# Mixture products taken from the gated x beside the gating, with mean and rstd applied after them

### Which function is being tuned?

```python
# x: (8, 100, 2048); _layernorm: (x - mean) / sqrt(var + eps) over the 2048 features
x = x + _L0_xattn_ref(_layernorm(x), ctx_4096, ...)      # attention
x = x + _L0_ffn_ref(_layernorm(x), W, b, A, B, ...)      # feed-forward
x = x + _L1_xattn_ref(_layernorm(x), ctx_4096, ...)      # channel gate
x = x + _L1_ffn_ref(_layernorm(x), A, B, Wr, br)         # mixture

def _L1_xattn_ref(x, channel_map, conv_w, bn_gamma, bn_beta):
    ...                                # mask: the 60 largest of the 100 tokens, per feature and batch
    crucial_features = crucial_channels * x
    subcrucial_features = (1.0 - crucial_channels) * x
    ...                                # max and mean over the 100 tokens of either, per feature and batch
    A_S1 = _norm_active(_conv1d(crucial_x, conv_w), bn_gamma, bn_beta)      # one factor per batch and feature
    A_S2 = _norm_active(_conv1d(subcrucial_x, conv_w), bn_gamma, bn_beta)
    return crucial_features * A_S1 + subcrucial_features * A_S2

def _L1_ffn_ref(x, A, B, Wr, br):      # A: (8, 16, 2048), B: (8, 2048, 16), Wr: (8, 2048)
    router_logits = jnp.einsum('bsd,hd->bsh', x, Wr) + br
    scores = H * jax.nn.softmax(router_logits, axis=-1)
    low = jnp.einsum('bsd,hrd->bshr', x, A)
    out = jnp.einsum('bshr,hor,bsh->bso', low, B, scores)
    return SCALING * out
```

### What was edited?

The last LayerNorm is no longer applied to x. A block's gated x is split into its float16 pair as soon as it stands: ScalarE copies it and GpSimd subtracts, both inside the gating loop. TensorE takes the low-rank product and the router's product of that pair, block by block in the same loop; the layout of `y` becomes block, part, token. Mean and rstd follow afterwards: the weights' sums over the features are made on TensorE ahead of the gating (`mix_sum`, `route_sum`), the token mean times that sum is taken off the products, and rstd enters the router's logits and, through the scores, the low-rank values. rstd is not spread over the partitions any more.

Three of the eight batches' gates of every block move from ScalarE to VectorE (a multiplication and an addition over 300 tokens, by factors copied to PSUM). In the pooling, one of four channel sums of every two blocks moves from ScalarE to VectorE. Router weights are loaded and split earlier, and so are the mixture's: `weight_lo` of the first lies in the last feed-forward blocks, of the second behind the first two blocks' features.

```diff
@@ -102,7 +102,7 @@
 
         (x,), _ = row(region_x, ("x", [P, J, NT], F32))
 
-        (y,), _ = row(region_y, ("y", [P, 2, J, NT], F16))
+        (y,), _ = row(region_y, ("y", [P, J, 2, NT], F16))
         (yf,), at_sel = row(region_y, ("yf", [P, J, NT], F32))
         (sel_rank,), at_sel = row(at_sel, ("sel_rank", [P, NR], F32))
         assert at_sel <= region_c
...
@@ -301,6 +308,7 @@
         V_BANK = [0, 1, 2, 3, 0, 1, 0]
         K_BANK = [2, 0, 2]
         HI_LO = ((0, 0), (0, 1), (1, 0))
+        SHARE = 5
 
         def lo_part(b, j):
 
...
@@ -708,14 +720,15 @@
                     pool.wait_ge(yt_ready, 2 * J + 2 * i + par + 1)
                     pool.wait_ge(sf_ready, 2 * i + par + 1)
                     pool.wait_ge(map_done, 4 * i + par + 1)
-                    pool.wait_ge(avg_done, 4 * i + par + 1)
+                    pool.wait_ge(avg_done, 3 * i + par + 1)
                     pool.sem_inc(pool_passed, 1)
                     nc.gpsimd.tensor_tensor(yt[:, par, :], blk(mask, 2 * i + par),
                                             blk(yf, 2 * i + par), ALU.mult).then_inc(cf_ready, 1)
                 for par in range(2):
                     pool.wait_ge(cf_ready, 2 * i + par + 1)
                     pool.wait_ge(map_done, 4 * i + par + 3)
-                    pool.wait_ge(avg_done, 4 * i + par + 3)
+                    if par == 0:
+                        pool.wait_ge(avg_done, 3 * i + 3)
                     pool.sem_inc(pool_passed, 1)
                     nc.gpsimd.tensor_tensor(sq[:, par, :], blk(yf, 2 * i + par), yt[:, par, :],
                                             ALU.subtract).then_inc(sf_ready, 1)
...
@@ -723,7 +736,9 @@
             with pool.Fori(0, J) as m:
                 pool.wait_ge(x3_ready, m + 1)
                 add_sum(3, m, acc_s)
-            low_parts(2 * J, yt)
+                pool.wait_ge(yhi_ready, 2 * J + m + 1)
+                pool.sem_inc(pool_passed, 1)
+                nc.gpsimd.tensor_tensor(part(y, m, 1), blk(x, m), part(y, m, 0), ALU.subtract).then_inc(ylo_ready, 1)
 
 
         @block.scalar
...
@@ -937,6 +952,8 @@
 
             nc.scalar.activation(up16[NR + 32:NR + 33, 0, :], up32[NR + 32:NR + 33, :], ACT.Copy, scale=WS)\
                 .then_inc(up_hi, 1)
+            act.wait_ge(wr_loaded, 16)
+            nc.scalar.activation(wr16[:, 0, :, :], wr32[:, :, :], ACT.Copy, scale=WS).then_inc(wr_hi, 1)
             split_y(1, J, yt)
             split_f(1, 1)
             split_f(2, 0)
...
@@ -951,25 +968,27 @@
                 squares(2, ACC4 + 1, m, m % 2)
                 if m == J - 4:
                     split_f(J - 1, 1)
+                if m == J - 2:
+                    act.wait_ge(main_done, J - 1)
+                    split_w(N_L, 0, 3, 0)
             std(2)
-            for n in range(2):
-                split_w(N_L + n, n, 3, ACC5)
+            split_w(N_L + 1, 1, 3, ACC5)
             def channel_sum(kind, par, m):
 
-                part = (yt, sq)[kind]
+                src = (yt, sq)[kind]
                 for b in range(NB):
                     h = b // 4
-                    place = (acc[:, h, :], (stp, pvo)[h][:, :], spill[:, 0, h, :], spill[:, 1, h, :])[2 * kind + par]
+                    place = (acc[:, h, :], (stp, pvo)[h][:, :], spill[:, 0, h, :])[2 * kind + par]
                     bank = place[:, b % 4 * NQ:(b % 4 + 1) * NQ]
-                    ins = nc.scalar.activation(bank, part[:, par, b * NQ:(b + 1) * NQ], ACT.Copy,
+                    ins = nc.scalar.activation(bank, src[:, par, b * NQ:(b + 1) * NQ], ACT.Copy,
                                                accum_out=maps[:, 1, kind, bass.ds(m + 1, 1), b:b + 1].rearrange("p o b -> p (o b)"))
                 return ins
 
             act.wait_ge(map_zero, 1)
             with act.Fori(0, J // 2) as i:
                 for kind, ready in enumerate((cf_ready, sf_ready)):
-                    for par in range(2):
-                        act.wait_ge(avg_done, 4 * i + 2 * kind + par + 1)
+                    for par in range(2 - kind):
+                        act.wait_ge(avg_done, 3 * i + 2 * kind + par + 1)
                         act.wait_ge(ready, 2 * i + par + 1 + 2 * kind)
                         channel_sum(kind, par, 2 * i + par).then_inc(avg_done, 1)
             act.wait_ge(bn_var, 1)
...
@@ -980,7 +999,7 @@
 
                 act.wait_ge(gated, m + 1)
                 one = slice(m, m + 1) if isinstance(m, int) else bass.ds(m, 1)
-                for b in range(NB):
+                for b in range(SHARE):
                     step, base = (att[:, kind, one, b:b + 1].rearrange("p o b -> p (o b)") for kind in range(2))
                     ins = nc.scalar.activation(yt[:, par, b * NQ:(b + 1) * NQ], blk(mask, m)[:, b * NQ:(b + 1) * NQ],
                                                ACT.Identity, scale=step, bias=base)
...
@@ -989,6 +1008,7 @@
             def square_gated(m, par):
                 act.wait_ge(x3_ready, m + 1)
                 square(3, m, par, sq)
+                nc.scalar.activation(part(y, m, 0), blk(x, m), ACT.Copy).then_inc(yhi_ready, 1)
 
             act.wait_ge(att_ready, 1)
             for par in range(2):
...
@@ -1000,10 +1020,7 @@
             for par in range(2):
                 square_gated(J - 2 + par, par)
             std(3)
-            act.wait_ge(up_loaded, 64)
-            nc.scalar.activation(wr16[:, 0, :, :], wr32[:, :, :], ACT.Copy, scale=WS).then_inc(up_hi, 1)
-            split_y(3, 2 * J, yt)
-            act.wait_ge(route_step, 3)
+            act.wait_ge(route_step, 6)
             nc.scalar.activation(re[0:NQ, :, :], rt[0:NQ, :, :], ACT.Exp).then_inc(route_exp, 1)
             act.wait_ge(low_ready, 2)
             nc.scalar.activation(lows16[:, 0, :], lows[:, :], ACT.Copy).then_inc(lowhi_ready, 1)
...
@@ -1021,6 +1037,11 @@
                         mm = nc.tensor.matmul(pvo[0:NQ, k * NB + b:k * NB + b + 1], src[:, b * NQ:(b + 1) * NQ],
                                               ones32[:, 0:1], start=True, stop=True)
                 mm.then_inc(stat_ready, 1)
+
+            def stats(u, acc_s, acc_q):
+
+                pe.wait_ge(eps_set, 2)
+                token_sums(u, acc_s, acc_q)
                 if u == 0:
                     pe.wait_ge(const_loaded, CONSTS)
                 pe.wait_ge(tok_mean, u + 1)
...
@@ -1336,17 +1357,43 @@
                     .then_inc(bn_total, 1)
 
 
-            stats(3, ln[3][0], ln[3][1])
-            pe.wait_ge(w_lo, N_L + 2)
-            product(0, w16[3][:, 0], y, J, y_ready(2)).then_inc(acc_done, 1)
-            pe.wait_ge(up_lo, 3)
-            product(2, wr16, y, J, rows=EH).then_inc(acc_done, 1)
+            mixa = w16[3][:, 0]
+            pe.wait_ge(w_lo, N_L + 1)
+            pe.wait_ge(wr_lo, 1)
+            pe.wait_ge(avg_done, 3 * J // 2 + 3)
+            for j in range(J):
+                for l in range(2):
+                    nc.tensor.matmul(pvo[:, 0:1], mixa[:, l, j, :], ones16[:, 0:1],
+                                     start=(j == 0 and l == 0), stop=(j == J - 1 and l == 1))
+            for l in range(2):
+                mm = nc.tensor.matmul(acc[0:NQ, 3, 0:J * EH], ones16[:, 0:NQ], wr16[:, l, :, :].rearrange("p j o -> p (j o)"),
+                                      start=(l == 0), stop=(l == 1))
+            mm.then_inc(mix_summed, 1)
+
+
+            pe.wait_ge(sums_kept, 2)
+            for j in range(J):
+                pe.wait_ge(ylo_ready, 2 * J + j + 1)
+                for l in range(2):
+                    for r in range(2 - l):
+                        for h in range(2):
+                            last = j == J - 1 and l == 1
+                            low = nc.tensor.matmul(acc[:, h, 0:NH_TOK], mixa[:, l, j, :], y[:, j, r, half(h)],
+                                                   start=(j == 0 and l == 0 and r == 0), stop=last)
+                            mm = nc.tensor.matmul(acc[0:EH, 2 + h, 0:NH_TOK], wr16[:, l, j, :], y[:, j, r, half(h)],
+                                                  start=(j == 0 and l == 0 and r == 0), stop=last)
+            low.then_inc(acc_done, 1)
+            mm.then_inc(acc_done, 1)
+            token_sums(3, ln[3][0], ln[3][1])
+            pe.wait_ge(tok_mean, 4)
+            spread_tokens(0, sco, 0).then_inc(mean_spread, 1)
             pe.wait_ge(acc_evac, ACC5 + 2)
             for b in range(NB):
-                mm = nc.tensor.transpose(pvo[0:NQ, b * EH:(b + 1) * EH], logit[0:EH, b * NQ:(b + 1) * NQ],
+                mm = nc.tensor.transpose(stp[0:NQ, b * EH:(b + 1) * EH], logit[0:EH, b * NQ:(b + 1) * NQ],
                                          ident32[0:EH, 0:EH])
             mm.then_inc(head_turned, 1)
-            pe.wait_ge(route_step, 7)
+            pe.wait_ge(route_step, 11)
+            pe.wait_ge(acc_evac, ACC5 + 3)
             for b in range(NB):
                 at = (b % 4) * NQ
```

(99 more changed lines are left out.)

3 lines of the change are left out of this document (1 added, 2 removed).

### What does the profiler show before the change?

How to read it: one execution, slowest core, us unless ns; L and a number is a source line. 1 busy time by engine, 2 the same in 40 slices (tenths; PEclk the granted TensorE clock), 3 DMA queues, 4 the chain that set the end, 5 groups by cost and what they waited for, 6 DMA issues and landing times.

```text
span 2371.6 us, 33914 instructions
## 1 busy us (share of the span) xinstructions
PE 2032.2 (86%) x11770; PEld 1190.0 (50%) x11770; DVE 1645.4 (69%) x4310; ACT 723.3 (30%) x1575; POOL 694.1 (29%) x566
## 2 busy tenths in 40 slices
PE   2899699999999999999999999897978999950057
PEld 2455355555555555555555555454554555540033
DVE  4878677887978878888698687793555422246783
ACT  3311313223223232232322322332332111138840
POOL 5400012324234242243332422121314110136450
PEclk9999899999999999999999999998988999975578
DMA  5153644224233252343332422553330211100002
GB/s 234 74 220 123 190 135 133 80 64 137 67 79 120 69 142 65 74 127 82 97 94 60 115 73 52 206 191 106 119 115 18 111 69 53 71 0 0 0 3 111
DMA packets 137154, 229.86 MB, mean 97 GB/s; under 512 B 69250, under 2 KB 89986, under 8 KB 132226
## 3 DMA queue, kind: packets, MB, share of 16 engines
q1 hardware_dynamic: 132420, 220.04, 29.9%
q0 software_dynamic: 4608, 8.20, 1.4%
HBM read 191.89 MB, written 26.21 MB: 92 GB/s over the span
## 4 chain that ended last, share of the span: by engine, by line
PE 73%; DVE 12%; ACT 5%; POOL 3%; issue 3%; DMA 2%; ACTq 0%; DVEq 0%; POOLq 0%; SPq 0%
PE acc L1047 18%; PE acc L1088 16%; PE acc L1101 11%; PE acc L1202 8%; PE acc L1113 5%; PE stp L1160 4%; PE pvo L1175 4%; DVE over L1499 4%; PE sco L1140 2%; POOL y L615 2%; POOL acc_s L606 2%; ACT spill L964 1%; PE sco L1186 1%; PE pvo L1021 1%; DMA w<-wkv 1%
## 5 line engine op out<-in xcount | busy, mean ns | idle before, releaser
L1499 DVE TENSOR_SCALAR_CACHE_REDUCE over<-t,best 128x622 f16<-128x622 f32 x640 | 521.6, 852 | 0.9
L1047 PE MATMUL acc<-y,w 128*128 128x400 f16 x2784 | 485.8, 336 | 30.0 <-POOL y L615 28.9
L1088 PE MATMUL acc<-c,wkv 128*128 128x411 f16 x2304 | 429.5, 340 | 20.9 <-DMA c<-latent_split 20.9
L636 POOL TENSOR_TENSOR p<-p,p 128x400 f16<-128x400 f32 (+1 forms) x224 | 218.2, 974 | 674.4 <-ACT p L842 673.9
L1047 PEld LDWEIGHTS acc<-y,w 128*128 128x128 f16 x2784 | 271.8, 99 | 241.2 <-POOL y L615 33.0
L1101 PE MATMUL acc<-wkv,c 128*128 128x384 f16 (+1 forms) x1920 | 345.8, 333 | 0.0
L1088 PEld LDWEIGHTS acc<-c,wkv 128*128 128x128 f16 x2304 | 223.1, 98 | 200.0 <-issue 28.9
L840 ACT ACTIVATE p<-stp 128x400 f32<-128x400 f32 (+1 forms) x224 | 112.5, 502 | 649.8 <-PE stp L1160 647.0
L1101 PEld LDWEIGHTS acc<-wkv,c 128*128 128x128 f16 (+1 forms) x1920 | 189.1, 101 | 131.6 <-issue 18.9
L606 POOL TENSOR_TENSOR acc_s<-acc_s,x 128x800 f32<-128x800 f32 x64 | 129.2, 2019 | 399.5 <-DVE x L1751 260.6
L1591 DVE TENSOR_REDUCE head_max<-sco 100x1 f32<-100x822 f32 x128 | 129.2, 1009 | 72.1 <-PE sco L1140 71.6
(11 more groups left out here) (199 smaller groups left out, 2627.9 us busy)
## 6 DMA issues: line engine op xcount, KB each, us to landing
t<-ctx SPq DMA_DIRECT2D x64, 722.0 KB, 4.4
c<-ctx SPq DMA_DIRECT2D x128, 361.0 KB, 3.7
w_a<-wo SPq DMA_DIRECT2D x32, 768.0 KB, 4.4
w<-w SPq DMA_DIRECT2D x16, 1024.0 KB, 4.8
w<-wq SPq DMA_DIRECT2D x12, 1024.0 KB, 6.7
x<-x SPq DMA_DIRECT2D x5, 1600.0 KB, 10.9
latent_split<-y SPq DMA_DIRECT2D x2, 3200.0 KB, 14.3
c<-latent_split SPq DMA_DIRECT2D x16, 400.0 KB, 6.4
```

Source lines behind the costliest of these rows:

```text
L636: nc.gpsimd.tensor_tensor(p16[0:w, k % 4, 1, :], p32[0:w, k % 2, :], p16[0:w, k % 4, 0, :], ALU.subtract).then_inc(plo_done, 1)
L1047: mm = nc.tensor.matmul(acc[0:rows, bank + h, 0:NH_TOK], wb[:, l, j, :], rhs[:, r, j, half(h)], start=(j == 0 and l == 0 and r == 0), stop ...
L1088: mm = nc.tensor.matmul(acc[:, K_BANK[m] + h, 0:SH], wkv[:, l, j, m * P:(m + 1) * P], c16[:, r, j, half(h, SH)], start=(j == 0 and l == 0 ...
L1499: nc.vector.tensor_scalar(over[:, side, :], t32[:, 2 * (q % TR) + side, NQ:NC], lst[:, side, probe:probe + 1], None, ALU.is_gt, ALU.add, a ...
```

### What were the times without the change?

| | |
|---|---|
| median of 3 runs | 2366.2 us (2366.1 to 2367.85) |
| the profiled execution | 2374.5 us, span 2371.6 us |
| TensorE matmuls, busy | 2032.2 us (86% of the span) |
| TensorE weight loads, busy | 1190.0 us (50%) |
| VectorE, busy | 1645.4 us (69%) |
| ScalarE, busy | 723.3 us (30%) |
| GpSimd, busy | 694.1 us (29%) |

### What happened to the run time?

New time over old: 0.9882, so faster.

The changed kernel takes 2340.93 us (median of 4, 2336.25 to 2343.44) where the one before, run beside it, takes 2367.02 us (2366.1 to 2373.43): ratio 0.9882, 95% interval 0.9858 to 0.9905, so by the ratio 28 us less, between 22 and 34 (the two medians differ by 26). The forecast was 2326 us, 2313 to 2340. The direction came as forecast; the gain is about 12 us smaller.

What follows compares the result with a forecast made beforehand. The prediction took ScalarE to pace pooling and gating, then a serial path behind them; 48 us saved, less 10 in gating and 2 in pooling, was given as 37 to 41 less: 2326 us, 2313 to 2340 in 8 of 10 cases.

Steps and rivals of the forecast that it cites:

- Pooling and gating are paced by ScalarE, TensorE idle: Last 250 us: ScalarE busy 68.36 of 68.50 us in pooling, 57.50 of 63.00 in gating; TensorE idles or waits.
- Without the normalising and the products, some 30 us remain behind the gating, 48 less: Behind the gating: normalising and following products leave the path; some 30 us with waits remain, saving about 48 us.
- Twelve matmuls in 4 us: Behind the gating: twelve matmuls remain after the last block's rest and take 4 us.
- The gating gives back about 10 us: Gating loop: GpSimd's sums and subtractions, with VectorE nearly always busy, make it end later, costing some 10 us.
- a last rest at 2280 instead of an end at 2267: Gating's end: GpSimd's last subtraction comes at about 2280 us, where the gating had ended at 2267.
- 4.7 us a block: Gating: GpSimd's sum (2.29) and subtraction (1.68) were expected to take 4.7 us a block, 75 us for 16.
- about 8 us a pair: Gating: VectorE's six operations of about 1 us plus four of 0.45, where 7.8 us was needed.
- ScalarE loses six of 16 gates a pair, and VectorE takes them: Gating: ScalarE loses six small gates a pair but gains two copies of 0.89 us, about even; VectorE gains four operations.
- The pooling gains nothing and may lose 2 us: Pooling: VectorE's fifth reduction makes 8.5 us of a pair's 8.6, so no gain; the weight split may lose 2 us.
- GpSimd's two operations at twice their times make the gating 147 us long, and about 2400 us in all: Strongest opposite case: VectorE's load slows GpSimd, gating ends 85 us later; chance of slower by over 0.2%: 0.03.
- 48 - 10 - 2: Whole kernel: 48 us saved behind the gating, 10 given back in gating, 2 in pooling; some 37 to 41 less.

### Why the direction was right and the gain smaller than forecast

The main cause of the measured gain is that the last LayerNorm's application and the two products behind it left the path: from the end of the gating to the first output matmul it took 78.4 us and takes 28.0. With only this part of the change the kernel took 2345.14 us, 23 us less by the medians than the one before, beside 26 with everything. The main cause of the shortfall is that VectorE and GpSimd exclude one another in the gating (a VectorE operation with both inputs in SBUF and a GpSimd operation do not advance together), which is 23.2 us longer than before. With GpSimd's subtraction left out of it the kernel took 2324.72 us, 16 less, a turn of two blocks 8.85 us instead of 11.41, and the gating was 3.1 us longer than before instead of 23.2.

Step by step:

- "Pooling and gating are paced by ScalarE, TensorE idle." Right: ScalarE was busy for 68.36 of 68.50 us of the pooling, and so its work could be shared out.
- "Without the normalising and the products, some 30 us remain behind the gating, 48 less." Right in size: 28.0 us remain, 50.4 less. The forecast's 30 also held the last block's subtraction on GpSimd; with the one that the matmuls wait for (1.75 us to the first of them) 29.7 remain, 48.7 less. Terms inside were off and in part balanced each other. Twelve matmuls in 4 us became 24 in 9.1 us: the last two blocks came together, and a matmul took 0.44 us at the clock of 1.2 GHz (granted clock 0.50) and 0.27 at 2.4 GHz (0.98), in an order that alternates between weights of 128 and of 8 columns; with matmuls of the same weights put together, the 24 took 6.5 us. The token sums took 2.9 us instead of 5.5 and the mean's spread 2.6 instead of 3.7, and TensorE came to them from work: the granted clock was 1.00 in the token sums and 0.74 in the spread, where before both followed on 71 us of idleness at a granted clock of 0.50.
- "The gating gives back about 10 us." This step failed: it gave back 23.2, or 21.5 without the subtraction counted above. (Its own figures, a last rest at 2280 instead of an end at 2267, less the 1.7 us counted elsewhere, say 11.) The load on GpSimd was seen as the limit, at 4.7 us a block, and the slowdown by sharing was put on GpSimd alone. GpSimd's two operations came out at 4.6 us a block, so that term was sized well; it was VectorE that set the longer turn. The trace of the kernel before had a warning: not only GpSimd's sums were stretched in it (2.4 to 2.7 us, 1.87 alone), but also five of VectorE's 16 multiplications (1.31 to 2.70 us; the others 0.99). They cost nothing there: the turn was 7.76 us with and without a long one, at ScalarE's pace. With GpSimd busy for 9.1 us of a turn, VectorE's operations with both inputs in SBUF wait too: 2.38 us for the multiplication and 1.67 for the addition, while the squares' addition, with an input in PSUM, stayed at 0.99. A turn took 11.41 us (5.7 a block). The wait was on the engine that was already full: I counted VectorE at "about 8 us a pair", from the durations of operations that had not waited, and those add up to 7.7.
- "ScalarE loses six of 16 gates a pair, and VectorE takes them." As an aid to the gating it brought nothing measurable. With all gates back on ScalarE a turn took 10.68 us instead of 11.41, and the kernel 2339.93 us, the same within the uncertainty. There VectorE's additions were still stretched (1.73 us), and it also waited 2.8 us a turn for ScalarE; the run doesn't separate the two.
- "The pooling gains nothing and may lose 2 us." Missed, the small way: it is 2.7 us shorter. Nine operations on VectorE were put at 8.5 us a turn; back to back they take 8.06, a little under 0.90 each, where ScalarE needed 8.6. With the channel sum and the gates on ScalarE the pooling was 4.7 us longer than with the gates alone on it, and the medians 5 us apart, with ranges that overlap. That pooling is 1.9 us longer than before, which fits the weight split behind the first features; that this split is the cause wasn't tested by itself.
- "GpSimd's two operations at twice their times make the gating 147 us long, and about 2400 us in all." This case did not come, and its sum is off: twice 2.29 and 1.68 is 7.9 us a block and 127 us for 16, which by the same reckoning gives about 2380.

The sum: 48 - 10 - 2 is 36, the forecast said 37 to 41, and its 2326 us stand for 40. In the traces there are 50.4 - 23.2 + 2.7 and 0.7 in small stages, 30.6; 28 (22 to 34) in the timings. The median of 2340.93 us lies a microsecond above the range given.

The Trainium skill, page "SBUF — State Buffer", section "Who interferes with whom", says that VectorE has one pair of SBUF ports to itself and shares the other with GpSimd, and that a VectorE instruction with two SBUF inputs contends with GpSimd's reads, who issues first deciding who blocks. This case's traces agree: the waiting VectorE operation ended 0.84 to 0.85 us after GpSimd's, the operation with one input in PSUM kept its 0.99 us beside the same GpSimd work, and either engine was at times the one that waited. Where the starts lie clearly apart, the later one waited (a multiplication begun 0.44 us after GpSimd's subtraction); where they lie 0.02 us apart, either did, and the trace can't tell the order. The same section holds that a VectorE instruction with at most one SBUF input doesn't contend, outside of the modes that use both port pairs; the gate operations with factors in PSUM lasted 0.46 us throughout (0.454 to 0.466).

What stays open: how much of the 2.56 us a turn between the changed gating and the one without the subtraction is exclusion proper and how much the order in which the engines meet. Giving VectorE's multiplication an input in PSUM, which would tell, wasn't tried.

### What carries over to other kernels?

When work moves into a loop where VectorE and GpSimd both run, add up those of VectorE's operations that read both inputs from SBUF and all of GpSimd's as if one engine did them, beside each engine's own sum; the turn is about as long as the largest of these, or somewhat longer. Here that gives 10.0 to 11.1 us, with 7.7 for VectorE and 7.1 for GpSimd alone, and 11.41 was measured. It is a guide and not a formula: with the subtraction moved to VectorE the largest of the sums was 9.7 and 10.60 was measured, with it left out 7.7 and 8.85. A clean duration in one turn (0.98 us) is no evidence for the loop: take the mean over the whole stage (1.40 here, in the kernel before), and look for the long ones, even where they cost nothing yet. And moving the second engine's operation onto the busy engine can shorten the turn (11.41 to 10.60 us). What paid here is to apply a per-token factor to a small product instead of to the large tensor: 50 us less behind the gating, for five small operations and one correction of 1.05 us there, and for the 23 us in the gating.

### What did the runs show of the hardware that was not expected?

- The exclusion costs less than a whole operation each time: the one that waited ended 0.85 us after the other where alone it lasts 0.98, and GpSimd's sum 1.74 us after where alone it lasts 1.87, so about 0.13 us of each is spent outside it.
- Matmuls of 400 columns that alternate between weights of 128x128 and of 128x8 took 0.27 us each at 2.4 GHz; with four of the same weights in a row they took 0.19, with two 0.22, and in the kernel before, with one kind throughout, 0.17 (17.54 us for 102). A weight load stood ahead of every matmul in all three. At 1.2 GHz it was 0.44 against 0.37. Whether it is the change of shape, or that weights change at every matmul, and why it costs time, the runs don't show.
